# First layer: attention sums in the product with the values and a division on turned blocks; second layer: the MLP in products of halves

## Chip, cores and metric
One NeuronCore of a Trainium2 chip. The metric is the device time of one execution in microseconds (us), lower is better. TensorE's clock has two levels here, 1.2 and 2.4 GHz; the granted clock is given as a share of the higher one.

## What is computed
Two transformer blocks, one after the other, on x of 8 samples x 256 tokens x 256 features in fp32, each with its own modulation from a condition vector. Cut to what matters:

```python
# layer 0 (16 heads of 16)
h = modulate(rmsnorm(x), sh, sc)
q, k, v = split(h @ qkv_w.T)                  # q, k: rmsnorm per head, rotation
attn = softmax(q k^T * 16**-0.5)              # 256 x 256 per head
x = x + g * ((attn @ v) @ proj_w.T + proj_b)
h2 = modulate(rmsnorm(x), sh2, sc2)
x = x + g2 * ((silu(h2 @ w1.T) * (h2 @ w3.T)) @ w2.T)     # hidden 682
# layer 1 (16 heads of 64)
h = modulate(layernorm(x), sh, sc)
q, k, v = split(h @ W_qkv)
attn = softmax(q k^T * 64**-0.5)
x = x + g * ((attn @ v) @ W_out + b_out)
h2 = modulate(layernorm(x), sh2, sc2)
x = x + g2 * (gelu(h2 @ W1 + b1) @ W2 + b2)               # hidden 1024
```

## The kernel before
The work is cut into 16 passes: pass n below 8 (NB) is sample n in the first layer, pass n from 8 on is sample n - 8 in the second. Every engine has its own program, written out by hand: a loop over n from -2 to 17 and, in it, over eight steps u (UNITS). In a step an engine does a bit of several passes: n is in its attention, `b = n - 1` in projection, second norm and up product, `d = n - 2` in the down product, `e = n + 1` and `f = n + 2` in first norm, queries and keys. `first(m)` and `second(m)` keep an item for one layer only. Between engines there are only semaphores; `Count.at(n, k)` is the value that a semaphore has after k items of pass n. What waits in an engine's program holds up all that is behind it.

PSUM has six banks T0 to T5, taken in turn by `claim`, which waits until the bank's last tile is read (`free_at`), and two fixed banks: V for attention outputs, R for sums in the first layer and for projection, down product and a part of the up product in the second.

First layer: `scores` (L395) gives scores with queries in the partitions, whose row maxima VectorE takes (`maxima`, L1069); the maxima are turned and taken into a second score product with keys in the partitions (`scores_T`, L413 and L418), and ScalarE's `exps` (L819) makes weights that are not normalised. `weigh_first(n, g)` multiplies them for eight heads with the values into V (L433), and with a tile of ones and zeros (`oh0`) into R (L438), which gives each head's sum over the keys on the 16 partitions of that head. `keep_weighed` copies V to `osb` (ScalarE, L841), `normalise` takes the reciprocal of R's half (L1169) and multiplies (L1171), and `project_first` (L460) reads the result. `weigh_first(n, 0)` is at step 5, `weigh_first(b, 1)` at step 0; `normalise` at steps 6 and 1. VectorE also has the rotation, norms and scaling of heads, `gate_projected`, `gate_down` and `swiglu`.

Second layer: a unit is a pair of heads. At step u TensorE has the scores of unit u + 2 (`unit_scores`, L354), the weighing of unit u - 1 (L450), the turning of the weights of unit u (L365) and queries and keys of unit u + 3 (`unit_qk`, L342); VectorE has the division of unit u + 1 (`normalise_weights`, L1082 and L1087), the maxima of unit u + 2 (L1075, scaled by L1078), half of the turned weights (L1094) and the low half of unit u + 3 (`unit_heads`, L1100); ScalarE has the exponentials of unit u + 2 (L829). Products for queries, keys and values are already made of halves: a value x is split into high (rounded to fp32r) and low = x - high, and a product is high*high + low*high + high*low in three fp32r instructions. The up product (`hidden`, L488, steps 6 and 7 of b) and the down product (`down_second`, L505, steps 3 and 4 of d) are plain fp32, for which the trace has two instructions each. GpSimd has the powers of the norms (L675, L679), the additions to X (L687, L692, L698, L707), and the low half of the tokens (`low_tokens`, L719), which VectorE's `high_tokens` (L1109) precedes. The first-layer weights and those of the second share memory; the second's are split in twelve pieces while pass 7 and 8 run (`piece_at`).

## Time and profile before

| | |
|---|---|
| timed, median of 3 runs | 952.71 us (951.05 to 953.8) |
| profiled execution: own time / span | 951.9 us / 950.1 us |
| mean granted TensorE clock | 0.965 |
| busy: TensorE (PE) | 859.1 us, 90% |
| busy: its weight loads (PEld) | 665.9 us, 70% |
| busy: VectorE (DVE) | 614.1 us, 65% |
| busy: ScalarE (ACT) | 440.9 us, 46% |
| busy: GpSimd (POOL) | 140.5 us, 15% |
| chain that ended last | PE 77%, DVE 12%, ACT 5%, issue 4% |

The span is the time between the first and the last instruction on the chip; the execution's own time is a little longer. The share of an engine is an average over a first layer (up to about 390 us), a stretch in which both layers overlap (about 340 to 460 us) and a second layer. The ends of matmuls are modelled, so a call's length is best taken from one start to the next.

### The profile page before, as it was taken

To read this page: it belongs to the slowest core of one execution; us is meant where nothing else is said; L and a number is where in the kernel's file an instruction comes from. 1 tells how busy PE (TensorE), PEld (TensorE's weight loads), DVE (VectorE), ACT (ScalarE), POOL (GpSimd) and SP (SyncE) were. 2 spreads that over 40 slices of the span, in tenths; PEclk is the share of its full clock that TensorE was granted. 3 is DMA by queue.
4 is the path that set the end of the run, shared out by engine and by line. 5 is a ranking of instruction groups with operands and counts; after the bars stand their busy time and mean duration, and the time that the engine had idled before them with its cause. 6 is when DMAs were issued, how large, how long until landed. Compare 5 with 4: busy or idle time off the path is not lost.

```text
span 950.1 us, 17983 instructions
## 1 busy us (share of the span) xinstructions
PE 859.1 (90%) x6800; PEld 665.9 (70%) x6800; DVE 614.1 (65%) x1475; ACT 440.9 (46%) x1174; POOL 140.5 (15%) x137
## 2 busy tenths in 40 slices
PE   3747789999999997978999999999999999999997
PEld 1325556767677766657887778788787787887775
DVE  4785886978879664576566467566566665665610
ACT  1225435444443435344445545745647456556421
POOL 1221221112122011101100111001011110020111
PEclk8779899999999999989999999999999999999999
DMA  8240000000000000000001101001001010010000
GB/s 309 78 182 2 12 2 1 18 2 18 18 2 18 1 18 1 17 1 1 17 1 46 66 2 34 1 1 34 1 1 34 1 34 2 1 34 1 6 29 33
DMA packets 12549, 25.77 MB, mean 27 GB/s; under 512 B 2041, under 2 KB 7185, under 8 KB 11953
## 3 DMA queue, kind: packets, MB, share of 16 engines
q1 hardware_dynamic: 12464, 24.63, 7.7%
q8 instruction: 56, 0.92, 0.4%
q14 instruction: 29, 0.23, 0.1%
HBM read 22.46 MB, written 2.16 MB: 26 GB/s over the span
## 4 chain that ended last, share of the span: by engine, by line
PE 77%; DVE 12%; ACT 5%; issue 4%; POOL 0%; POOLq 0%; DVEq 0%
PE T L488 12%; PE T L342 9%; PE V L450 6%; PE T L365 6%; PE R L471 6%; PE T L354 6%; PE R L505 6%; PE T L384 5%; PE T L496 4%; PE T L321 3%; PE V L433 3%; DVE nm L1069 2%; PE R L438 2%; PE T L395 2%; PE T L460 2%
## 5 line engine op out<-in xcount | busy, mean ns | idle before, releaser
L829 ACT ACTIVATE pt<-T,negb 128x256 f32<-128x256 f32 x256 | 118.1, 476 | 55.9 <-DVE negb L1078 55.9
L488 PE MATMUL T<-h,ffn 128*128 128x256 f32 x576 | 134.3, 386 | 2.2 <-ACT pt L829 1.8
L1100 DVE TENSOR_TENSOR qk<-T,qk 128x512 fp32r<-128x512 f32 x64 | 44.3, 691 | 128.9 <-ACT qk L792 128.9
L841 ACT COPY osb<-V 128x256 f32<-128x256 f32 x80 | 29.9, 374 | 201.0 <-PE V L450 162.5
L488 PEld LDWEIGHTS T<-h,ffn 128*128 128x128 f32 x576 | 108.2, 192 | 18.4 <-issue 3.1
L342 PE MATMUL T<-hx,w_high 128*128 128x256 f32 x512 | 107.8, 293 | 4.7 <-ACT pt L829 2.5
L1069 DVE TENSOR_REDUCE nm<-T 128x2 f32<-128x512 f32 x128 | 79.4, 684 | 30.9 <-PE T L395 27.2
L819 ACT ACTIVATE pt<-T 128x512 f32<-128x512 f32 x128 | 66.1, 603 | 66.9 <-PE T L418 66.9
L1087 DVE TENSOR_SCALAR pt<-pt,rinv 128x256 f32<-128x256 f32 x256 | 94.5, 432 | 2.2
L1075 DVE TENSOR_REDUCE negm<-T 128x2 f32<-128x512 f32 x128 | 82.0, 681 | 16.0 <-PE T L354 15.9
L342 PEld LDWEIGHTS T<-hx,w_high 128*128 128x128 f32 x512 | 84.1, 191 | 5.2 <-issue 5.0
L354 PE MATMUL T<-qk 64*128 64x256 f32 x768 | 64.1, 299 | 17.9 <-DVE qk L1100 12.2
L354 PEld LDWEIGHTS T<-qk 64*128 64x128 f32 x768 | 51.3, 190 | 37.9 <-ACT qk L792 21.8
L365 PEld LDWEIGHTS T<-ident,pt 128*128 128x128 f32 x512 | 55.4, 142 | 25.3 <-issue 21.1
L342 PE MATMUL T<-hx,w_low 128*128 128x256 f32 x256 | 72.5, 283 | 0.0
L450 PE MATMUL V<-pt,area 128*64 128x256 f32 x512 | 71.0, 399 | 1.2 <-DVE pt L1094 1.2
L365 PE MATMUL T<-ident,pt 128*128 128x128 f32 x512 | 70.5, 281 | 0.0
L505 PE MATMUL R<-ffn,hact 128*128 128x256 f32 x256 | 57.7, 379 | 1.9 <-issue 1.0
L471 PE MATMUL R<-wo,osb 128*128 128x256 f32 x256 | 57.7, 379 | 0.5 <-issue 0.5
L1094 DVE COPY pt<-T 128x512 f32<-128x512 f32 x64 | 44.0, 687 | 20.1 <-PE T L365 20.1
L776 ACT ACTIVATE h<-T,ab 128x256 f32<-128x256 f32 x64 | 33.1, 576 | 49.4 <-PE T L313 49.4
L692 POOL TENSOR_TENSOR X<-X,pg 128x512 f32<-128x512 f32 x16 | 20.3, 1269 | 234.2 <-DVE pg L1181 234.2
(144 smaller groups left out, 1480.8 us busy)
## 6 DMA issues: line engine op xcount, KB each, us to landing
g<-gates SPq DMA_DIRECT2D x24, 256.0 KB, 3.4
w_raw<-in_W_qkv SPq DMA_DIRECT2D x1, 3072.0 KB, 10.1
X<-in_x SPq DMA_DIRECT2D x8, 256.0 KB, 10.5
ffn<-in_W SPq DMA_DIRECT2D x2, 1024.0 KB, 6.3
out<-X SPq DMA_DIRECT2D x8, 256.0 KB, 2.5
w_raw<-in_adaT SPq DMA_DIRECT2D x2, 768.0 KB, 5.8
w_raw<-in_W_mod SPq DMA_DIRECT2D x2, 768.0 KB, 8.1
wo<-in_W_out SPq DMA_DIRECT2D x1, 1024.0 KB, 12.2
```

Source lines behind the costliest of these rows:

```text
L342: ins = mm(bank[:, q * NTOK:(q + 1) * NTOK], w[:, k, c:c + P], hx[:, n % 2, x, k, :], start=(k + j == 0), stop=(k + j == FT + 1))
L354: ins = mm(banks[hh][0][:, t * NTOK:(t + 1) * NTOK], x[r, 0, t * P:(t + 1) * P], y[r, 1, :], start=(j == 0), stop=(j == 2))
L365: ins = tr(bank[:, kt * NTOK + t * P:kt * NTOK + (t + 1) * P], src[:, t * NTOK + kt * P:t * NTOK + (kt + 1) * P], ident[:, :])
L450: ins = mm(V[64 * hh:64 * hh + 64, 0:NTOK], vf[:, n % 2, kt, 64 * hd:64 * hd + 64], weight_T(hd)[:, kt * NTOK:(kt + 1) * NTOK], start=(kt ...
L471: ins = mm(R[:, t * D:(t + 1) * D], osb[:, o_tile(n, k), t * P:(t + 1) * P], wo[1][:, k, :], start=(k == 0), stop=(k == KO[1] - 1))
L488: ins = mm(bank[:, j * NTOK:(j + 1) * NTOK], ws[:, k, c:c + P], h2[:, k, :], start=(k == 0), stop=(k == FT - 1))
L505: ins = mm(R[:, t * D:(t + 1) * D], hact[:, k, t * P:(t + 1) * P], w2[1][:, k, :], start=(k == 0), stop=(k == HID[1] - 1))
L819: a.activation(prob(n, 2 * u + hh), bank[:, :], ACT.Exp, scale=SCALE[0]).then_inc(ex_ok.sem, 1)
L829: ins = a.activation(weight(n, 2 * u + hh)[:, c], bank[:, c], ACT.Exp, bias=negb[:, u % 2, hh, t:t + 1], scale=SCALE[1], accum_out=rsum[:, ...
L1069: v.tensor_reduce(nm[:, u // 4, :, col], bank[:, :].rearrange("p (t k) -> p t k", t=TT), AX.X, ALU.max, negate=True).then_inc(max_ok.sem, 1)
L1075: ins = v.tensor_reduce(negm[:, hh, :], bank[:, :].rearrange("p (t k) -> p t k", t=TT), AX.X, ALU.max, negate=True)
L1087: ins = v.tensor_scalar(x, x, rinv1[:, u % 2, hh, t:t + 1], None, ALU.mult)
```

## The change
First layer: the tile of values `vz` now holds 16 columns of values and 16 of ones for each head. One product per head gives 16 rows of weighed values and 16 of sums; the heads of a group go to the two halves of a bank, V for g = 0 and R for g = 1, and the products with `oh0` are gone. `normalise` turns the bank in blocks of 32x32 on VectorE (to `vt`), takes 16 reciprocals for each partition, multiplies (to `vd`) and turns back into `osb`. ScalarE's copy of V is gone. Second layer: W1, W2, h2 and the hidden values are split into halves, and both products take three fp32r instructions each. VectorE splits h2 (`halve_tokens2`), makes the high half of the hidden values (`high_hidden`) and now the low half of the tokens too (`halve_tokens`); GpSimd makes the low half of the hidden values (`low_hidden`). From n = 8 on GpSimd first waits in each step for VectorE's division of that step (`after_division`), `spread2` is one step later, and on VectorE `norm2` moves from ahead of the division to behind `unit_heads`. W1 is loaded earlier, to the memory of `vz`; the tiles share memory in another way.

```diff
             def weigh_first(n, g):
-                pe.wait_ge(o_ok.sem, o_ok.at(n, g))
-                pe.wait_ge(ot_ok.sem, ot_ok.at(n - 1, g + 1))
+                pe.wait_ge(vt_ok.sem, vt_ok.at(n - 1, g + 1))
+                bank = (V, R)[g]
                 for hh in range(2):
                     for kt in range(TT):
                         for q in range(4):
                             hd = 8 * g + 2 * q + hh
-                            mm(V[32 * q:32 * q + 32, 0:NTOK], vz[:, n % 2, kt, hd, :], prob(n, hd)[:, kt * NTOK:(kt + 1) * NTOK],
-                               start=(hh + kt == 0), stop=(hh + kt == 2))
-                for hh in range(2):
-                    for kt in range(TT):
-                        for q in range(4):
-                            ins = mm(R[32 * q:32 * q + 32, g * NTOK:(g + 1) * NTOK], oh0[:, hh, :], prob(n, 8 * g + 2 * q + hh)[:, kt * NTOK:(kt + 1) * NTOK],
-                                     start=(hh + kt == 0), stop=(hh + kt == 2))
+                            ins = mm(bank[32 * q:32 * q + 32, hh * NTOK:(hh + 1) * NTOK], vz[:, n % 2, kt, hd, :],
+                                     prob(n, hd)[:, kt * NTOK:(kt + 1) * NTOK], start=(kt == 0), stop=(kt == TT - 1))
...
+            def hidden_second(n, i):
+                if n == NB:
+                    pe.wait_ge(wl1_ok, 4)
+                pe.wait_ge(h2l_ok.sem, h2l_ok.at(n, 1))
...
+                        for e, (w, x) in enumerate([(w1_high, 0), (w1_low, 0), (w1_high, 1)]):
+                            ins = mm(bank[:, j * NTOK:(j + 1) * NTOK], w[:, k, c:c + P], h2x[:, x, k, :], start=(k + e == 0), stop=(k + e == FT + 1))
...
             def down_second(n, t):
-                    pe.wait_ge(a_ok.sem, a_ok.at(n, 4))
+                    pe.wait_ge(al_ok.sem, al_ok.at(n, 4))
                 for k in range(HID[1]):
-                    ins = mm(R[:, t * D:(t + 1) * D], hact[:, k, t * P:(t + 1) * P], w2[1][:, k, :], start=(k == 0), stop=(k == HID[1] - 1))
+                    for e, (x, w) in enumerate([(hact_high, w2_high), (hact_low, w2_high), (hact_high, w2_low)]):
+                        ins = mm(R[:, t * D:(t + 1) * D], x[:, k, t * P:(t + 1) * P], w[:, k, :], start=(k + e == 0), stop=(k + e == HID[1] + 1))
...
+            def after_division(n, u):
+                pool.wait_ge(pn_ok.sem, pn_ok.at(n, 2 * u + 2))
+
+            def low_hidden(n, i):
+                pool.wait_ge(ah_ok.sem, ah_ok.at(n, i + 1))
+                g.tensor_tensor(hact_low[:, 2 * i:2 * i + 2, :], hact[:, 2 * i:2 * i + 2, :], hact_high[:, 2 * i:2 * i + 2, :].bitcast(F32), ALU.subtract).then_inc(al_ok.sem, 1)
...
+            def halve_tokens2(n):
+                dve.wait_ge(h2_ok.sem, h2_ok.at(n, 2))
+                v.tensor_copy(h2x[:, 0, :, :], h2[:, :, :]).then_inc(h2h_ok.sem, 1)
+                dve.wait_ge(h2h_ok.sem, h2h_ok.at(n, 1))
+                v.tensor_tensor(h2x[:, 1, :, :], h2[:, :, :], h2x[:, 0, :, :].bitcast(F32), ALU.subtract).then_inc(h2l_ok.sem, 1)
...
             def normalise(n, g):
                 dve.wait_ge(av_full.sem, av_full.at(n, g + 1))
-                dve.wait_ge(o_ok.sem, o_ok.at(n, g + 1))
-                to = osb[:, o_tile(n, g), :]
-                v.reciprocal(rinv[:, :], R[:, g * NTOK:(g + 1) * NTOK]).then_inc(rc_ok.sem, 1)
+                v.transpose(vt[:, :], (V, R)[g][:, :]).then_inc(vt_ok.sem, 1)
+                dve.wait_ge(vt_ok.sem, vt_ok.at(n, g + 1))
+                blocks = vt[:, :].rearrange("p (h b c) -> p b h c", h=2, c=32)
+                r = rinv[:, :].rearrange("p (b h) -> p b h", h=2)
+                v.reciprocal(r, blocks[:, :, :, 16]).then_inc(rc_ok.sem, 1)
                 dve.wait_ge(rc_ok.sem, rc_ok.at(n, g + 1))
-                v.tensor_tensor(to, to, rinv[:, :], ALU.mult).then_inc(ot_ok.sem, 1)
+                v.tensor_tensor(vd[:, :].rearrange("p (b h c) -> p b h c", h=2, c=16), blocks[:, :, :, 0:16], bcast(r, 3, 16), ALU.mult).then_inc(dv_ok.sem, 1)
+                dve.wait_ge(dv_ok.sem, dv_ok.at(n, g + 1))
+                v.transpose(osb[:, o_tile(n, g), :], vd[:, :]).then_inc(ot_ok.sem, 1)
...
+        piece1_at = {(NB, 6): [0], (NB, 7): [1], (NB + 1, 0): [2], (NB + 1, 1): [3]}
+        piece2_at = {(NB + 2, 1): [0, 1], (NB + 2, 2): [2, 3]}
```

VectorE's program of the second layer, from the end of step 4 to step 6 of a pass, before (L1037 is the second norm, L1191 the gating of the down product):

```order
L1017 BN_STATS stat<-X 128x6 x2
L1020 COPY held<-mhalf 128x1
L1022 BN_AGGR aggr<-stat 128x2 x2
L1030 TENSOR_SCALAR msq<-aggr 128x2
L1037 TENSOR_SCALAR xn<-X,aggr,rstd 128x256 x2
L1082 RECIPROCAL rinv<-rsum 128x4
L1087 TENSOR_SCALAR pt<-pt,rinv 128x256 x4
L1075 TENSOR_REDUCE negm<-T 128x2 x2
L1078 TENSOR_SCALAR negb<-negm 128x4
L1094 COPY pt<-T 128x512
L1100 TENSOR_TENSOR qk<-T,qk 128x512
L1191 TENSOR_TENSOR dg<-R,g 128x512
```

The same program after the change, from step 5 on (L1064 is the norm, L1109 and L1114 the division, L1102 the maxima, L1127 the splitting, L1243 the gating):

```order
L1109 RECIPROCAL rinv<-rsum 128x4
L1114 TENSOR_SCALAR pt<-pt,rinv 128x256 x4
L1102 TENSOR_REDUCE negm<-T 128x2 x2
L1105 TENSOR_SCALAR negb<-negm 128x4
L1121 COPY pt<-T 128x512
L1127 TENSOR_TENSOR qk<-T,qk 128x512
L1064 TENSOR_SCALAR xn<-X,aggr,rstd 128x256 x2
L1243 TENSOR_TENSOR dg<-R,g 128x512
L1109 RECIPROCAL rinv<-rsum 128x4
L1114 TENSOR_SCALAR pt<-pt,rinv 128x256 x4
L1144 CAST h2x<-h 128x512
L1146 TENSOR_TENSOR h2x<-h,h2x 128x512
```

The norm has moved from ahead of step 5's division to behind its splitting, and the two instructions that split h2 stand between step 6's division and its maxima.

GpSimd's program for one pass in the second layer, before, starting at step 1 (powers L675 and L679, additions to X, low half of the tokens L719):

```order
L675 TENSOR_TENSOR rstd<-msq,mhalf 128x2
L687 TENSOR_TENSOR X<-X,g 128x512
L692 TENSOR_TENSOR X<-X,pg 128x512
L719 TENSOR_TENSOR hx<-h,hx 128x512
L679 TENSOR_TENSOR rstd<-msq,mhalf 128x2
L707 TENSOR_TENSOR X<-X,dg 128x512
L698 TENSOR_TENSOR X<-X,g 128x512
```

After the change, starting at step 0:

```order
L739 TENSOR_TENSOR hact_low<-hact,hact_high 128x512 x2
L691 TENSOR_TENSOR rstd<-msq,mhalf 128x2
L703 TENSOR_TENSOR X<-X,g 128x512
L739 TENSOR_TENSOR hact_low<-hact,hact_high 128x512 x2
L708 TENSOR_TENSOR X<-X,pg 128x512
L695 TENSOR_TENSOR rstd<-msq,mhalf 128x2
L723 TENSOR_TENSOR X<-X,dg 128x512
L714 TENSOR_TENSOR X<-X,g 128x512
```

The low half of the tokens has left GpSimd, four low halves of the hidden values have come in, two at step 0 and two at step 1.

## Rows read from the trace of the kernel before

**Rows 1.** Busy time: stretch, length, then PE, PEld, DVE, ACT, POOL (count), clock, DMA

```profile
661.64:673.83 12.19, 12.19 (x84) 10.19 (x82) 4.76 (x11) 11.85 (x32) 0.00 (x0) 1.00 0.00 0
650.00:700.00 50.00, 48.90 (x357) 39.95 (x357) 32.66 (x77) 29.46 (x84) 5.87 (x5) 1.00 0.07 17
202.75:223.46 20.71, 20.58 (x248) 14.95 (x241) 19.78 (x48) 7.00 (x15) 4.05 (x5) 1.00 0.06 21
```

**Rows 2.** Groups of instructions: line, engine, tiles, count | busy us, mean ns | idle before

```profile
L1094 DVE COPY pt<-T 128x512 f32<-128x512 f32 x64 | 44.0, 687 | 20.1 <-PE T L365 20.1
...
L438 PE MATMUL R<-pt,oh 128*32 128x256 f32 x512 | 30.5, 379 | 0.0
...
L1169 DVE RECIPROCAL rinv<-R 128x256 f32<-128x256 f32 x16 | 28.0, 1749 | 1.1 <-ACT osb L841 1.1
...
L1082 DVE RECIPROCAL rinv<-rsum 128x4 f32<-128x4 f32 x64 | 10.8, 169 | 0.8 <-ACT pt L829 0.8
...
L1171 DVE TENSOR_TENSOR osb<-osb,rinv 128x256 f32<-128x256 f32 x16 | 6.8, 426 | 0.5
```

**Rows 3.** The chain that ended last, two pieces: start us, us, what

```profile
703.26 3.45 PE R L505 x16
709.66 1.44 PE T L342 x12
```

**Rows 4.** Timeline of TensorE, one first-layer pass: start us, us, instruction [idle before]

```profile
185.27 0.50 PE L413 MATMUL T<-nmT,sel 32*128 32x512 f32 x4
...
201.91 0.74 PE L395 MATMUL T<-qk_even 32*128 32x256 f32 x16
...
217.78 0.51 PE L413 MATMUL T<-nmT,sel 32*128 32x512 f32 x4
...
220.44 1.91 PE L438 MATMUL R<-pt,oh 128*32 128x256 f32 x32
...
222.28 0.74 PE L395 MATMUL T<-qk_even 32*128 32x256 f32 x16
...
226.60 0.50 PE L413 MATMUL T<-nmT,sel 32*128 32x512 f32 x4
```

**Rows 5.** Timeline of VectorE, the maxima of steps 5, 7 and 1

```profile
202.75 2.48 DVE L1069 TENSOR_REDUCE nm<-T 128x2 f32<-128x512 f32 x4 [3.19 <-PE T L395]
...
215.16 2.47 DVE L1069 TENSOR_REDUCE nm<-T 128x2 f32<-128x512 f32 x4
...
223.50 2.48 DVE L1069 TENSOR_REDUCE nm<-T 128x2 f32<-128x512 f32 x4
```

**Rows 6.** Timeline, waits around sum calls in passes 0, 6, 7 and 8

```profile
104.84 2.48 DVE L1069 TENSOR_REDUCE nm<-T 128x2 f32<-128x512 f32 x4 [1.64 <-PE T L395]
...
344.41 0.69 DVE L1105 TENSOR_TENSOR w_low<-w_raw,w_high 128x512 fp32r<-128x512 f32 x1 [3.55 <-ACT w_high L796]
...
370.60 0.69 DVE L1105 TENSOR_TENSOR w_low<-w_raw,w_high 128x512 fp32r<-128x512 f32 x1 [5.46 <-ACT w_high L796]
...
398.05 0.59 ACT L837 COPY pt<-T 128x512 f32<-128x512 f32 x1 [6.09 <-PE T L365]
```

**Rows 7.** Instructions of L1087: duration ns min/median/max, first and last start

```profile
L1087 DVE TENSOR_SCALAR pt<-pt,rinv x256: 340/348/1453, 384.6 to 902.8; 128x256 f32<-128x256 f32 x128
```

**Rows 8.** Timeline of the second layer, around the scores and GpSimd

```profile
654.46 1.27 POOL L698 TENSOR_TENSOR X<-X,g 128x512 f32<-128x512 f32 x1 [1.91 <-DMA g<-gates]
654.71 1.05 DVE L1078 TENSOR_SCALAR negb<-negm 128x4 f32<-128x4 f32 x1
...
674.66 0.98 PE L354 MATMUL T<-qk 64*128 64x256 f32 x12 [0.44 <-issue]
...
713.46 0.69 DVE L1100 TENSOR_TENSOR qk<-T,qk 128x512 fp32r<-128x512 f32 x1 [1.89 <-ACT qk L792]
...
714.26 0.97 PE L354 MATMUL T<-qk 64*128 64x256 f32 x12
```

**Rows 9.** Timeline of TensorE in pass 1, a call behind waits

```profile
128.43 5.38 PE L488 MATMUL T<-h,ffn 128*128 128x256 f32 x16 [0.40 <-issue]
```

More of the change, by code:

```diff
@@ L475, in hidden @@
             def hidden(n, i):
[L476 to L477 removed]
+                pe.wait_ge(ffn_in[0], 16 * 3)
                 pe.wait_ge(h2_ok.sem, h2_ok.at(n, 2))
[L479 removed]
+                bank, full = claim(pe, "hid", n, i)
+                for j in range(2):
+                    c = (2 * (i // 2) + j) * P
+                    for k in range(FT):
+                        ins = mm(bank[:, j * NTOK:(j + 1) * NTOK], (w1[0], w3)[i % 2][:, k, c:c + P], h2[:, k, :], start=(k == 0), stop=(k == FT - 1))
+                ins.then_inc(full, 1)
+            def hidden_second(n, i):
+                if n == NB:
+                    pe.wait_ge(wl1_ok, 4)
+                pe.wait_ge(h2l_ok.sem, h2l_ok.at(n, 1))
+                if i == 0:
                     bank, full = R, hid_full.sem
@@ L743, in _ @@
                             add_projected(m)
-                        for m in second(e):
-                            low_tokens(m)
-                        for m in passes(b):
+                        for m in first(b):
                             spread2(m)
                     if u == 5:
+                        for m in second(b):
+                            spread2(m)
                         for m in first(f):
@@ L759, in _ @@
                             add_down(m)
+                    if u < 2:
+                        for m in second(d):
+                            low_hidden(m, 2 * u)
+                            low_hidden(m, 2 * u + 1)
         @block.scalar
@@ L908, in _ @@
                     if u == 5:
-                        for m in first(n):
-                            keep_weighed(m, 0)
                         for m in second(b):
@@ L1218, in _ @@
                             normalise_weights(m, w)
+                    if u == 6:
+                        for m in second(b):
+                            halve_tokens2(m)
                     for m, w in unit_at(n, u + 2):
@@ L1226, in _ @@
                             unit_heads(m, w)
+                    if u == 5:
+                        for m in second(b):
+                            norm2(m)
                     for m, w in unit_at(n, u + 5):
```

133 lines of the change are left out of this document (73 added, 60 removed).

## The prediction
> **What bounds the kernel now.** I read the busy time by stretch first, then the groups of instructions, then the chain that ended last, then single stretches of the timeline on TensorE and VectorE. The reader should see that TensorE looks full everywhere (48.90 of 50 us in the second layer, 20.58 of 20.71 in the first) [rows 1], and that this doesn't settle the question: its ends are modelled, so a full TensorE may still stand a few tenths before each call. What decides is how late the other engines are behind it.
>
> In the first layer a pass takes 41.3 us (L413 of step 2 at 185.27 and at 226.60) [rows 4]. VectorE is busy for 19.78 of the 20.71 us from the step-5 maxima to the step-1 maxima [rows 1], without one wait in between, and the step-0 scores (L413) start at 217.78, just after the step-7 maxima end at 215.16 + 2.48 = 217.64 [rows 4, 5]. So in this half of a pass VectorE is nearly as late as TensorE. In the other half VectorE waits 3.19 us for the step-5 scores [rows 5]. In the second layer the step is a loop of TensorE scores, VectorE maxima, ScalarE exponentials and the splitting of queries and keys. At 674.66 the scores start after 0.44 us of idling [rows 8].
>
> **Removed from the first layer: the products for the sums.** L438 has 512 instructions, 30.5 us of busy time [rows 2]. Start to start one call of 32 takes 222.28 - 220.44 = 1.84 us [rows 4], and there are 16 calls: 29.4 us of TensorE. The calls for the values stay as long as they are (32 instructions of 256 columns).
>
> **The turned division.** Before, VectorE spends 1.75 us in a reciprocal of 256 elements and 0.43 in a multiplication [rows 2], 2.2 us with the gap. After: a transposition of 512 elements out of PSUM, a reciprocal of 16, a multiplication of 256, a transposition of 256. No row shows a transposition. Its cheap bound is a plain copy or multiplication of the same size (0.69 and 0.43 us), its dear bound two passes over the data (1.37 and 0.85) [rows 2]. The reciprocal of 4 took 0.17 and that of 256 took 1.75 [rows 2], so 16 come to 0.17 + 12 x 1.58 / 252 = 0.24. The sum is 0.69 + 0.24 + 0.43 + 0.43 = 1.79, 1.85 with two more gaps: VectorE gains about 0.35 us a call. With the dear bound it is 3.0, a loss of 0.8. I take the copy's price, since the moved elements are the same and one to one.
> The Trainium skill (VectorE: DVE Perf Modes, The three transpose paths) gives 311 ns for a 128x128 transposition on VectorE; scaled by columns that would be an estimate of 1.24 and 0.62 us, and the division would be about 0.3 us longer than now instead of 0.35 shorter. No row here shows it.
>
> **What that is worth in the first layer.** For a steady pass, from the step-5 scores (201.91) to the step-2 scores (226.60) TensorE needs 24.69 us now and 24.69 - 3.68 = 21.0 without two sum calls. VectorE's chain for the same stretch starts with the maxima at 202.75 and ends with the step-1 maxima at 223.50 + 2.48 = 225.98 [rows 4, 5]; it contains one division and loses 0.35 us: 225.63, and scores_T can start at about 225.75. So the pass gets 0.85 to 0.9 us shorter and not 3.7: after the change TensorE waits for VectorE at steps 0 and 2. The work in front of that wait is VectorE's head norms, rotation, scaling and gating, which the change leaves alone. Four passes (2 to 5) look like this: **-3.6 us**.
> In passes 0 and 1 the gaps are wider. In pass 0 VectorE waits 1.64 us for the scores that stand behind a sum call [rows 6], plus 0.35 for one division: -2.0. Pass 1 as a steady one: -0.9. Together **-2.9**.
> Passes 6 and 7 have no head work for a later pass. At 344.41 VectorE has stood 3.55 us, for a ScalarE copy that is queued behind the keeping of V, which waits for the sum call [rows 6]; that copy of V is gone too. There both sum calls count, less 0.3 for the norm that the turned tile waits for: -3.4, and -0.4 for the division before the projection. In pass 7 VectorE waits 5.46 us for the same pair [rows 6]: -1.8, and the last sum call (step 0 of pass 8) stands straight ahead of the turning of the weights for which ScalarE waits 6.09 us [rows 6]: -1.8. One more division: -0.4. Together **-7.8**.
>
> **Second layer, products of halves.** A call of 16 plain fp32 instructions takes 3.45 us, 12 of halves take 1.44 [rows 3]: 0.216 and 0.120 us each. A product is two of the first or three of the second: 0.431 against 0.360. With 16 up and 16 down products that is 2.28 us a pass on TensorE, 0.57 for each of the four steps (3, 4, 6, 7) that hold them; times eight 18 us. I go through the steps:
> - Step 3: the loop is ready well before TensorE, so all of the 0.57 comes: **-0.57**.
> - Steps 4 to 6: halving the tokens on VectorE adds one subtraction (about 0.65). The norm (L1037) moves behind the splitting of step 5, which takes it off the chain ahead of the maxima, but the turned tile of h2 (L313), which TensorE has between the values and the next scores, must then wait for it. Working along: the splitting (L1100 at 713.46) comes at about 712.55, ends at 713.15, the norm ends at 713.85, L313 takes 0.45, the scores start at 714.4, against 714.26 now [rows 8]. TensorE alone would have been there at 713.1. At step 6 the halving of h2 (0.42 + 0.69) stands ahead of the maxima; against it the weights' division no longer meets GpSimd. I put the sum of the three steps at **0**, with -1.0 and +0.8 as its ends.
> - Step 7 to step 0: ScalarE is busy for 11.85 of 12.19 us with exponentials, gelus and table loads [rows 1], and the scores at 674.66 wait for what comes out at its end [rows 8]. The 0.57 of step 7 is lost; **-0.1** is left.
> - Step 1: two casts of hact (0.35 each) stand ahead of the division, which in turn no longer takes the blocked 1.45 us (its median is 0.348) [rows 7]; GpSimd then starts its power and its 1.3 us addition behind the division, and these now lie over the little scaling of the maxima (L1078). That a GpSimd addition holds such an instruction is seen at 654.71: 1.05 us instead of 0.17, while L698 runs from 654.46 to 655.73 [rows 8]. Working along: **+0.5** (0 to +1.1).
> The Trainium skill (SBUF — State Buffer, SBUF: two separate sides) calls the port pair that VectorE and GpSimd share an exclusive lock: whoever starts first keeps it for the whole instruction. By that rule the trace agrees (1.05 for 0.17), and it speaks against the change: four more GpSimd subtractions a pass hold the port, each for about 1.27 us.
> Sum: -0.17 a pass, six passes (10 to 15): **-1.0 us** where TensorE's books say -13.7. The four subtractions of hact on GpSimd (1.27 each as its other additions) end before step 3 needs them; uncovered they would cost 5 us a pass.
>
> **Once only.** W1 and W2 are halved in eight pieces: ScalarE 0.64 and VectorE 0.77 each (as the pieces of the first weights), some 11 us. Six fall into steps with 1 us or more to spare, the pairs at steps 1 and 2 of pass 10 not quite: **+2.0**. The W1 transfer starts some ten steps before its use and is hidden. **Tail:** behind the last attention nothing but TensorE's chain runs; two down calls of 32 and one up (3 x 1.14 us), against them the halving of h2 (1.1) and the last cast and subtraction (about 0.9): **-1.4**.
>
> **Sum:** -3.6 - 2.9 - 7.8 - 1.0 + 2.0 - 1.4 = -14.7 on the profiled execution's 951.9 us: 937.2. The three timed runs have their median at 952.71, 0.8 higher, so **938.0** to compare with them.
>
> **Rivals.**
> - The TensorE savings land: 29.4 + 18 us, 904 us. Against it stands that VectorE has no wait in its 20.7 us [rows 1]. Half of it is possible, if VectorE's stretch is looser than it looks (transpositions cheaper than a copy, instructions meeting GpSimd less): 915 to 928. Chance 0.15.
> - The transpositions are dear (half way to the dear bound, +0.6 us, or all the way, +1.15; 16 calls, some 10 of them on the chain): 944 to 950 us. Chance 0.15.
> - The clock. TensorE will stand some 1.5 us twice in a first-layer pass. In pass 1 a call of 16 took 5.38 us [rows 9] instead of some 3.6 (3.45 from start to start, as in rows 3): part of it ran at 1.2 GHz, right behind short waits. One such drop a pass, where nothing covers it, would cost 1.8 us in four to six passes: 945 to 949. The Trainium skill (TensorE: Matmul & The Clock Gate, A second HAM failure mode: psum-queue depth-cycling) says that small idle gaps between groups of matmuls, if they come often, let the clock swing between its levels; by that rule this case would come. The full clock in all three stretches of rows 1, short waits included, speaks against it. Chance 0.1.
> - Slower: VectorE, ScalarE and GpSimd, not TensorE, set the second layer. Each pass gets 3.5 us more of VectorE and 3.8 net of GpSimd. If the GpSimd additions at steps 1 and 6 block the chain twice each (4 x 1.27 us less what is blocked now, about 2), a pass costs 3 us more than forecast: 7 x 3 = 21, 959 us. It decides from 14.7 / 7 = 2.1 us a pass on. Chance 0.12. Near the point of balance (within 0.3%, 2.9 us, about what a measurement can tell here): 0.07.
>
> **How the numbers follow.** Forecast 0.41 (931 to 944), dear transpositions 0.15, clock 0.1, half the TensorE savings 0.15, no change 0.07, slower 0.12. The range 922 to 952 leaves out the far end of the first rival and most of the slower case: some 0.2. Faster 0.81, same 0.07, slower 0.12.
>
> **What the new profile would show.** First-layer passes of about 40.4 us, TensorE idle before L413's successor at steps 0 and 2 with VectorE's maxima as releaser; transpositions near 0.7 and 0.43 us; passes 6 and 7 shorter by 3 us and more. In the second layer 63.5 us a pass, the up and down calls of 24 instructions at 2.9 us, waits in front of the scores of steps 6, 7, 1 and 2. I am wrong if first-layer passes fall under 39 us (VectorE wasn't the bound), or if a second-layer pass leaves 62.5 to 64.5 us.

## The result, and the profile after

| | before | after |
|---|---|---|
| median beside each other | 953.25 us (951.05 to 954.02, 4 runs) | 944.07 us (943.71 to 946.64, 4 runs) |
| ratio | | 0.991, 95% interval 0.989 to 0.994 |
| profiled execution: own time / span | 951.9 / 950.1 us | 946.64 / 944.9 us |
| mean granted TensorE clock | 0.965 | 0.953 |

9.2 us faster. The forecast was 14.7 us faster, to 938.0, in a range of 922 to 952; the time lies in the range, and several terms of the sum do not hold. All runs were in the fast state, and the profiled execution after is the longest of its four, 2.6 us above their median. The first page after, busy times and then the chain that ended last:

```profile
PE 827.1 (88%) x6544; PEld 654.2 (69%) x6544; DVE 626.0 (66%) x1568; ACT 437.5 (46%) x1150; POOL 171.2 (18%) x161
...
PE 61%; DVE 21%; ACT 8%; issue 6%; DMA 1%; DVEq 0%; POOL 0%; POOLq 0%; ACTq 0%
```

TensorE lost 32 us of busy time and the kernel lost 9. On the chain TensorE went from 77% to 61% and VectorE from 12% to 21%; a DMA has appeared with 1%. To see where the time went, the span is cut at three calls that both kernels have; their starts stand in the chain (here of the kernel after: the last queries-and-keys call of the first layer, the first projection of pass 8, and the last up call of pass 15):

```profile
278.93 3.63 PE T L329 x8
...
474.39 3.45 PE R L476 x16
...
920.91 2.93 PE R L503 x12
```

The stretches, all read in profiled executions:

| us | before | after | early W1 (first experiment) |
|---|---|---|---|
| to the last first-layer queries and keys | 281.02 | 278.93 | 278.06 |
| from there to the first projection of pass 8 | 196.25 | 195.46 | 184.29 |
| from there to the last up call | 452.82 | 446.52 | 446.64 |
| from there to the end | 20.0 | 24.0 | 21.4 |

**First layer.** A steady pass is now 278.93 - 238.39 = 40.54 us from call to call, and was 41.34. TensorE's timeline of one such pass after the change, its first call and all its waits, and then the one wait of the same pass before:

```profile
197.80 3.70 PE L329 MATMUL T<-w_first,h 128*128 128x512 f32 x8
201.43 0.75 PE L403 MATMUL T<-qk_even 32*128 32x256 f32 x16
...
214.61 1.97 PE L487 MATMUL T<-h,ffn 128*128 128x256 f32 x8 [0.85 <-DVE dg L1243]
217.00 0.50 PE L421 MATMUL T<-nmT,sel 32*128 32x512 f32 x4 [0.43 <-DVE nm L1096]
...
225.34 0.50 PE L421 MATMUL T<-nmT,sel 32*128 32x512 f32 x4 [1.18 <-DVE nm L1096]
...
230.92 0.75 PE L403 MATMUL T<-qk_odd 32*128 32x256 f32 x16 [0.44 <-DVE qk_odd L1210]
```

```profile
232.21 0.74 PE L395 MATMUL T<-qk_odd 32*128 32x256 f32 x16 [0.44 <-DVE qk_odd L1163]
```

2.9 us of waiting, all released by VectorE, where there were 0.44: this is where most of the saved TensorE time of 3.7 us a pass went. The division, by its groups (count | busy, mean ns | idle before), answers to L1169 and L1171 in [rows 2]:

```profile
L1215 DVE STREAM_TRANSPOSE vt<-V 128x512 f32<-128x512 f32 x8 | 5.7, 708 | 0.0
L1219 DVE RECIPROCAL rinv<-vt 128x16 f32<-128x16 f32 x16 | 4.1, 254 | 0.6
L1221 DVE TENSOR_TENSOR vd<-vt,rinv 128x256 f32<-128x256 f32 x16 | 6.8, 425 | 0.6
L1223 DVE STREAM_TRANSPOSE osb<-vd 128x256 f32<-128x256 f32 x16 | 7.1, 445 | 0.6
```

**Between the layers.** SP's queue, and what waited for its transfer (timeline, other instructions left out; two transfers of gates, then W1, then ScalarE, VectorE and TensorE):

```profile
445.25 0.69 DVE L1243 TENSOR_TENSOR dg<-T,g 128x512 f32<-128x512 f32 x1 [3.86 <-PE T L511]
445.97 0.32 SPq L665 DMA_DIRECT2D g<-gates  x1
446.38 0.38 SPq L674 DMA_DIRECT2D g<-gates  x1
446.81 0.42 SPq L661 DMA_DIRECT2D vz<-in_W  x1
453.62 0.62 ACT L827 CAST w_high<-vz 128x512 fp32r<-128x512 f32 x1 [12.03 <-DMA vz<-in_W]
454.27 0.69 DVE L1136 TENSOR_TENSOR w_low<-vz,w_high 128x512 fp32r<-128x512 f32 x1 [8.33 <-ACT w_high L827]
...
458.93 3.32 PE L487 MATMUL T<-h,ffn 128*128 128x256 f32 x7 [7.61 <-ACT pt L861]
```

W1 is issued only at 446.81, because SP's program has it behind the gates of the pass before, and those wait for the end of a gating (L1243 at 445.25). ScalarE already stands at its first cast of W1 (12.03 us), VectorE behind it (8.33), the exponentials that share ScalarE's queue come late, and TensorE stands 7.61 us.

**Second layer.** A pass is 711.26 - 648.70 = 62.56 us (up call to up call). The kernel before has passes of two lengths: three of 63.6 to 63.75 us, and the last two of 63.04. Here are the steps of one pass, from one score call to the next, for both kernels and for four that come below:

| step, us | 1 | 2 | 3 | 4 | 5 | 6 | 7 | 0 | pass |
|---|---|---|---|---|---|---|---|---|---|
| before | 8.06 | 7.82 | 8.27 | 7.83 | 7.60 | 8.39 | 7.89 | 7.74 | 63.60 |
| before, last two | 8.05 | 7.83 | 8.27 | 7.83 | 7.60 | 7.83 | 7.89 | 7.74 | 63.04 |
| after, and early W1 | 8.34 | 7.83 | 7.70 | 7.25 | 8.36 | 7.93 | 7.31 | 7.83 | 62.55 |
| plain MLP | 7.84 | 7.83 | 8.27 | 7.83 | 7.79 | 7.84 | 7.89 | 7.74 | 63.03 |
| plain MLP, no GpSimd wait | 8.04 | 7.83 | 8.28 | 7.83 | 7.79 | 7.83 | 7.89 | 7.74 | 63.23 |
| halves, norm back | 8.34 | 7.83 | 7.70 | 7.25 | 8.74 | 8.46 | 7.30 | 7.85 | 63.47 |
| halves, no GpSimd wait | 10.77 | 9.43 | 7.82 | 7.25 | 8.36 | 8.06 | 7.30 | 9.43 | 68.42 |

The change takes 0.57 to 0.58 us from each of the steps 3, 4 and 7, which hold a product of halves, and adds to steps 5 and 1. The score calls around step 7, before (first two) and after:

```profile
659.03 0.98 PE L354 MATMUL T<-qk 64*128 64x256 f32 x12 [0.49 <-issue]
...
666.92 0.97 PE L354 MATMUL T<-qk 64*128 64x256 f32 x12
```

```profile
652.20 0.98 PE L362 MATMUL T<-qk 64*128 64x256 f32 x12 [0.62 <-issue]
...
659.51 0.98 PE L362 MATMUL T<-qk 64*128 64x256 f32 x12
```

The two lengths before differ at step 6 alone. In the three long passes the scaling of the maxima (L1078) meets GpSimd's addition L698, as in [rows 8], and takes 1.05 to 1.17 us. In the last two the addition, which waits for a transfer of gates, starts just behind it:

```profile
782.05 0.17 DVE L1078 TENSOR_SCALAR negb<-negm 128x4 f32<-128x4 f32 x1
...
782.15 1.27 POOL L698 TENSOR_TENSOR X<-X,g 128x512 f32<-128x512 f32 x1 [2.27 <-DMA g<-gates]
```

The weights' division has the same median as in [rows 7], but its long instances are gone (longest 1.18 us, and was 1.45). Its group before and after:

```profile
L1087 DVE TENSOR_SCALAR pt<-pt,rinv 128x256 f32<-128x256 f32 x256 | 94.5, 432 | 2.2
...
L1114 DVE TENSOR_SCALAR pt<-pt,rinv 128x256 f32<-128x256 f32 x256 | 73.9, 352 | 2.3
```

**Tail.** From the last split of h2 to the last down product (timeline of four engines, then windows over the up and the down call: busy times of PE, PEld, DVE, ACT, POOL, then the granted clock):

```profile
920.16 0.69 DVE L1146 TENSOR_TENSOR h2x<-h,h2x 128x512 fp32r<-128x512 f32 x1
920.91 0.58 PE L503 MATMUL R<-h2x,w_high 128*128 128x256 f32 x1 [2.76 <-DVE h2x L1146]
...
928.29 0.84 ACT L888 ACTIVATE hact<-T,b1c 128x256 f32<-128x256 f32 x2 [0.60 <-PE T L503]
928.61 1.26 POOL L739 TENSOR_TENSOR hact_low<-hact,hact_high 128x512 fp32r<-128x512 f32 x1 [0.36 <-DVE hact_high L1150]
929.16 1.00 DVE L1150 CAST hact_high<-hact 128x512 fp32r<-128x512 f32 x1 [0.63 <-ACT hact L888]
930.24 1.26 POOL L739 TENSOR_TENSOR hact_low<-hact,hact_high 128x512 fp32r<-128x512 f32 x1 [0.36 <-DVE hact_high L1150]
931.55 0.58 PE L522 MATMUL R<-w_high,hact_high 128*128 128x256 f32 x1 [3.36 <-POOL hact_low L739]
```

```profile
920.90:924.30 3.40, 3.39 (x17) 3.40 (x18) 0.00 (x0) 0.37 (x1) 1.28 (x1) 0.57 0.24 78
...
931.50:940.10 8.60, 8.55 (x48) 8.40 (x48) 0.00 (x0) 0.00 (x0) 0.00 (x0) 0.65 0.00 0
```

TensorE stands 2.76 us for the split of h2 and 3.36 us for the last subtraction, and both calls behind these waits run partly at 1.2 GHz. That is not so each time. In the early-W1 kernel the same wait has the full clock behind it, and its tail is 2.6 us shorter, 1.3 at the up call and 1.3 at the down call:

```profile
908.99 0.39 PE L503 MATMUL R<-h2x,w_high 128*128 128x256 f32 x1 [2.76 <-DVE h2x L1146]
```

```profile
908.99:912.39 3.40, 3.40 (x28) 3.40 (x29) 0.43 (x1) 1.00 (x3) 1.52 (x2) 1.00 0.24 81
```

### The profile page after: what moved, and what is told of

It is laid out like the page before. It is cut to its first block, busy times and chain, and to the rows that moved or that the text cites. A ratio compares the mean times of both kernels' runs of the same rounds, so it can differ in the third digit from the quotient of the medians.

```text
span 944.9 us, 17563 instructions
## 1 busy us (share of the span) xinstructions
PE 827.1 (88%) x6544; PEld 654.2 (69%) x6544; DVE 626.0 (66%) x1568; ACT 437.5 (46%) x1150; POOL 171.2 (18%) x161
## 4 chain that ended last, share of the span: by engine, by line
PE 61%; DVE 21%; ACT 8%; issue 6%; DMA 1%; DVEq 0%; POOL 0%; POOLq 0%; ACTq 0%
PE T L350 7%; PE R L476 6%; PE V L455 6%; PE T L362 5%; PE T L373 5%; PE T L487 5%; DVE nm L1096 4%; PE T L503 4%; PE R L522 4%; ACT pt L861 3%; PE T L329 3%; PE T L392 3%; PE T L511 2%; ACT pt L851 2%; DVE negm L1102 2%
## 5 line engine op out<-in xcount | busy, mean ns | idle before, releaser
L1127 DVE TENSOR_TENSOR qk<-T,qk 128x512 fp32r<-128x512 f32 x64 | 44.3, 691 | 122.1 <-ACT qk L819 122.1
L487 PE MATMUL T<-h,ffn 128*128 128x256 f32 x384 | 93.0, 394 | 11.7 <-ACT pt L861 7.9
L873 ACT COPY osb<-V 128x256 f32<-128x256 f32 x64 | 24.2, 378 | 150.2 <-PE V L455 150.2
L487 PEld LDWEIGHTS T<-h,ffn 128*128 128x128 f32 x384 | 73.0, 196 | 25.0 <-issue 14.1
L1102 DVE TENSOR_REDUCE negm<-T 128x2 f32<-128x512 f32 x128 | 82.0, 682 | 9.4 <-PE T L362 9.2
L1114 DVE TENSOR_SCALAR pt<-pt,rinv 128x256 f32<-128x256 f32 x256 | 73.9, 352 | 2.3
L708 POOL TENSOR_TENSOR X<-X,pg 128x512 f32<-128x512 f32 x16 | 20.4, 1273 | 229.0 <-DVE pt L1114 153.8
L739 POOL TENSOR_TENSOR hact_low<-hact,hact_high 128x512 fp32r<-128x512 f32 x32 | 40.5, 1283 | 85.1 <-DVE pt L1114 74.4
```

Of the source, the lines that this page charges most:

```text
L487: ins = mm(bank[:, j * NTOK:(j + 1) * NTOK], (w1[0], w3)[i % 2][:, k, c:c + P], h2[:, k, :], start=(k == 0), stop=(k == FT - 1))
L1102: ins = v.tensor_reduce(negm[:, hh, :], bank[:, :].rearrange("p (t k) -> p t k", t=TT), AX.X, ALU.max, negate=True)
L1114: ins = v.tensor_scalar(x, x, rinv1[:, u % 2, hh, t:t + 1], None, ALU.mult)
L1127: v.tensor_tensor(low.rearrange("p q c -> p (q c)"), bank_of("q1", n, u)[:, :], high.bitcast(F32).rearrange("p q c -> p (q c)"), ALU.subtr ...
```

## The experiments

All medians are beside runs of the kernel before at 952.4 to 953.7 us. Theory A is the prediction's: VectorE bounds the first-layer pass. The rivals were that TensorE's savings land, and that the second layer loses.

**W1 one pass earlier in SP's program.**

```diff
                 for m in passes(n - 1):
-                    if m == NB:
+                    if m == NB - 1:
                         sp.wait_ge(av_full.sem, av_full.at(NB - 1, 2))
                         sp.dma_start(w1[1], ins["W1"]...)
```

> The changed kernel with one line moved: SyncE issues the load of W1 one pass earlier in its program, behind the same semaphore (last weighing of pass 7), so ahead of the waits for the gating of pass 6. Theory A (the load starts at 446.8 us because it is queued behind two transfers that wait for gates, and ScalarE, then TensorE for 7.6 us, stand for it): 935 to 938 us, 6 to 9 us less than the changed kernel's 944. Theory B (the loss in passes 8 and 9 is the splitting of W1 itself on ScalarE and VectorE): 942 to 944 us.

Measured: **932.88 us** (ratio 0.979, 0.977 to 0.981), 11.2 below the kernel after. SP's queue:

```profile
382.69 0.33 SPq L661 DMA_DIRECT2D vz<-in_W  x1
...
443.44 0.32 SPq L665 DMA_DIRECT2D g<-gates  x1
```

The transfer starts 64 us earlier, and the stretch between the layers takes 184.29 us instead of 195.46: 11.2 us, as much as the medians differ by (table above). The profiled executions differ by 3.5 us more, 0.9 in the first layer and 2.6 in the tail, which the moved line does not touch. The late W1 cost 11 us, and it was one line.

**Each first-layer weighing product twice.** On the kernel after: `weigh_first` runs its 32 instructions two times, which puts the 29.4 us of TensorE that the change removed back without any other part of it.

```diff
+                for again in range(2):
                     for hh in range(2):
                         for kt in range(TT):
                             for q in range(4):
```

> The changed kernel with each first-layer weighing product made twice into the same bank (the second overwrites the first), that is 16 x 1.84 = 29 us of TensorE put back and nothing else. Theory A (after the change VectorE, not TensorE, bounds the steady first-layer passes, with some 3 us of slack on TensorE in each): steady passes 40.5 -> 41.3 us, and in all +10 to +14 us, most of it in passes 0 and 6 to 8: 954 to 958 us. Theory B (TensorE bounds them): +29 us, 973 us.

Measured: **954.04 us** (1.0007, 0.9994 to 1.0019), 10.0 more than the kernel after. A steady pass takes 41.17 us (197.93 to 239.09), 0.6 more than 40.55, for 3.7 us more of TensorE:

```profile
202.16 3.66 PE L442 MATMUL V<-pt,vz 128*32 128x256 f32 x64
...
218.09 3.66 PE L442 MATMUL R<-pt,vz 128*32 128x256 f32 x64
```

So 3.0 of the 3.7 us are hidden behind VectorE in the steady passes, and of the four waits above only the 0.44 us is left. Against the profiled execution of the kernel after, pass 0 takes 1.6 us more and the stretch between the layers 201.05 instead of 195.37 us: there the sum call was on the path, as the prediction has it.

**No wait of GpSimd for the division.** On the kernel after, the four lines with `after_division` are left out.

```diff
-                    if n >= NB:
-                        for m, w in unit_at(n, u + 1):
-                            after_division(m, w)
```

> The changed kernel without GpSimd's wait for VectorE's division. Theory A (the wait only moves GpSimd's additions from the division onto the next small instruction; my forecast): 943 to 946 us. Theory B (keeping GpSimd off the division is what took 1.1 us off each second-layer pass, where 0.2 was forecast): 949 to 953 us, second-layer passes of 63.3 us and more, and the division's mean back from 352 to over 400 ns.

Measured: **978.37 us** (1.026, 1.024 to 1.028), 34 us more than the kernel after, far beyond what either theory gave. A pass takes 797.36 - 728.97 = 68.4 us. One step 1 of it (VectorE's division is L1111):

```profile
751.20 4.21 DVE L1111 TENSOR_SCALAR pt<-pt,rinv 128x256 f32<-128x256 f32 x4
751.27 1.42 POOL L703 TENSOR_TENSOR X<-X,g 128x512 f32<-128x512 f32 x1
752.64 2.61 POOL L739 TENSOR_TENSOR hact_low<-hact,hact_high 128x512 fp32r<-128x512 f32 x2
...
760.07 1.04 PE L362 MATMUL T<-qk 64*128 64x256 f32 x12 [2.86 <-DVE qk L1124]
```

Four scalings that take 1.15 us together take 4.21: three GpSimd instructions of 4 us in a row lie over them, and TensorE stands 2.86 us behind them. By the table of steps the loss is at steps 0, 1 and 2 (1.6, 2.4 and 1.6 us). The Trainium skill (SBUF — State Buffer, SBUF: two separate sides) calls the port pair of VectorE and GpSimd an exclusive lock held for a whole instruction. By that rule the trace agrees: 4.21 us for 1.15.

**The second layer's MLP in plain fp32.** On the kernel after: the up and down products as before, W1, W2, h2 and the hidden tile not split, the GpSimd wait kept. W1 is then not cast, so its lateness does not matter either.

```diff
-                        for e, (w, x) in enumerate([(w1_high, 0), (w1_low, 0), (w1_high, 1)]):
-                            ins = mm(..., w[:, k, c:c + P], h2x[:, x, k, :], ...)
+                        ins = mm(..., w1[1][:, k, c:c + P], h2[:, k, :], ...)
...
-                    for e, (x, w) in enumerate([(hact_high, w2_high), (hact_low, w2_high), (hact_high, w2_low)]):
+                    ins = mm(..., hact[:, k, t * P:(t + 1) * P], w2[1][:, k, :], ...)
```

> The changed kernel with the second layer's up and down products in plain fp32 as before, without the splitting of W1, W2, h2 and the hidden values on VectorE, ScalarE and GpSimd; all else as changed. ScalarE then never waits for W1. Theory A (halves are worth next to nothing in a steady pass, since the other engines set it): 935 to 938 us, the changed kernel less the wait for W1. Theory B (halves are worth the 1.1 us a pass that was gained): 942 to 945 us, second-layer passes of 63.5 us.

Measured: **933.94 us** (0.9795, 0.978 to 0.981). That is the early-W1 kernel within 1.1 us: all the halving of the MLP, 18 us of TensorE, is worth about 1 us. Passes take 63.03 us against 62.56 with halves (0.47 each), and the tail is 20.0 against 21.4. The table of steps shows how: halves take 0.57 us from each of the steps 3, 4 and 7, and give back 0.57 at step 5, 0.09 at steps 6 and 0 each and 0.50 at step 1, where two casts stand ahead of the division.

**The same without the wait.** Both edits, so that of the change in the second layer only the place of the norm (with its power one step later) and the low half of the tokens remain. These two are still changed, so the "nothing of the second" in the text below does not hold.

> The first layer changed, and nothing of the second: up and down products in plain fp32 as before, no splitting of W1, W2, h2 and the hidden tile, and GpSimd without its waits for the division. Theory A (GpSimd's additions meet the weights' division, and the wait behind the division alone makes a second-layer pass shorter: with plain products and the wait a pass took 63.03 us, without both it took 63.7 in the kernel before): passes of 63.7 us again, 7 x 0.65 = 4.5 us more than the 933.9 of the kernel with plain products and the wait: 938.5 us. Rival (the wait is worth something only beside the four GpSimd subtractions of the halves, and the 0.65 us come from the order of the step): 934 us, passes of 63.0. Either way the first layer alone accounts for at least 14 us of the gain.

Measured: **937.39 us** (0.983, 0.9815 to 0.985), passes of 767.52 - 704.28 = 63.24. The wait is worth 0.2 us a pass with plain products, all of it at step 1, not 0.65, and 5.8 with halves. The kernel as a whole lost 3.5 us; 2.2 of it lie between the first projection of pass 8 and the last up call, the rest was not located. In three passes the scaling of the maxima meets GpSimd's addition again (1.03 to 1.22 us), and step 6 takes 7.85 to 8.04 us there, where the kernel before took 8.4. The chain there is almost TensorE alone (here the shares of the stretch from 640 to 770):

```profile
by line: PE T L350 18.4%; PE T L373 12.6%; PE V L455 12.5%; PE T L362 11.4%; PE R L518 10.6%; PE R L476 10.6%; PE T L501 8.7%; PE T L392 8.6%; PE R L501 4.0%; PE T L321 1.7%; issue 0.9%
```

**The second norm back in front of the division.** On the early-W1 kernel: `norm2` of the second layer and GpSimd's `spread2` where they were before.

```diff
                         for m in first(b):
-                            spread2(m)            # u == 4
-                        for m in second(b):
-                            spread2(m)            # u == 5
+                        for m in passes(b):
+                            spread2(m)            # u == 4
...
+                    if u == 5:
+                        for m in second(b):
+                            norm2(m)
                     for m, w in unit_at(n, u + 1):
                         for m in second(m):
                             normalise_weights(m, w)
```

> Made from the kernel with the early W1 transfer (932.9 us, second-layer passes of 62.56 us). In the second layer the second norm stands ahead of step 5's division again, as in the kernel before, and GpSimd's power for it one step earlier. What is open: with plain products and no GpSimd wait a second-layer pass still took 63.24 us against 63.7 before, so 0.46 us a pass come from what is left of the change there, the norm's new place and the low half of the tokens on VectorE instead of GpSimd. Theory N (the norm's place): passes of about 63.0, 6 or 7 x 0.46 = 3 us more, 936 us. Theory G (the GpSimd subtraction that is gone): 932.9 us, passes of 62.56.

Measured: **941.23 us** (0.987, 0.985 to 0.989), 8.4 more than early W1, passes of 63.49 us. The place of the norm and of its power counts for 0.93 us a pass beside the halves, 0.4 at step 5 and 0.5 at step 6, twice what was expected. VectorE, in front of step 5's division:

```profile
691.74 0.73 DVE L1062 TENSOR_SCALAR xn<-X,aggr,rstd 128x256 f32<-128x256 f32 x2 [0.82 <-POOL rstd L695]
692.60 1.14 DVE L1112 TENSOR_SCALAR pt<-pt,rinv 128x256 f32<-128x256 f32 x4
```

Here 0.82 us of waiting for GpSimd's power and 0.73 of norm stand in front of division and maxima. Behind the splitting they cost less: step 5 takes 8.36 us and not 8.74.

**First layer: two scalings of the norm to ScalarE, first try.** On the early-W1 kernel. `norm2` of the first layer leaves VectorE's step 5 and is done by ScalarE. As built, the edit took the line `if u == 5:` out with it, so VectorE's head sums and head norms, which stand behind it, were also done at step 4, in front of the step-5 maxima.

```diff
# VectorE
-                    if u == 5:
-                        for m in first(b):
-                            norm2(m)
                         for m in first(f):
                             head_sums(m, 0)
...
# ScalarE, step 5
+                for t in range(TT):
+                    ins = a.activation(xn2[:, t, :], X[:, n % NB, t, :], ACT.Identity, scale=rstd2[:, t:t + 1])
```

> Made from the kernel with the early W1 transfer (932.9 us). In the first layer the second norm's two scalings (0.61 us on VectorE) are done by ScalarE, which has waits of 2 to 5 us in every step of a first-layer pass. Theory A (VectorE's chain from the step-5 maxima to the step-1 maxima sets the first-layer pass): a steady pass goes from 40.53 to about 39.9 us, six to eight passes, 4 us: 929 us. Rival B (TensorE or the round trip through ScalarE bounds the pass now that the sum products are gone): 932.9 us, passes of 40.5. Rival C (the scalings in ScalarE's queue delay the tanh or the exponentials behind them): 934 to 937 us.

Measured: **951.11 us** (0.998, 0.9966 to 0.9987), passes of 44.35 us instead of 40.55. This says nothing on the scalings; it shows what 6 us of VectorE work in front of the maxima cost. TensorE, then the windows around that call:

```profile
255.03 0.80 PE L421 MATMUL T<-nmT,sel 32*128 32x512 f32 x4 [4.25 <-DVE nm L1106]
```

```profile
250.00:256.00 6.00, 1.75 (x28) 1.15 (x24) 5.55 (x17) 0.15 (x1) 0.76 (x1) 0.74 0.00 0
256.00:262.00 6.00, 6.00 (x36) 5.16 (x30) 4.10 (x11) 3.24 (x7) 0.00 (x0) 0.69 0.00 0
```

TensorE stands 4.25 us, and the clock is at 1.2 GHz in part of the stretch behind.

**The same with the last pass's subtractions on VectorE** (the next experiment's edit).

> The two edits together on the early W1 transfer: second norm of the first layer scaled by ScalarE, last pass's subtractions on VectorE. If both theories hold they add up, as they touch different stretches: 926 to 928 us. If neither: 932.9 us.

Measured: **950.24 us** (0.9966, 0.995 to 0.998). The same misplaced head sums are in it; 0.9 us less, as the tail edit gives by itself.

**The last pass's subtractions on VectorE.** On the early-W1 kernel, for pass 15 alone:

```diff
             def high_hidden(n, i):
                 v.tensor_copy(hact_high[...], hact[...]).then_inc(ah_ok.sem, 1)
+                if n == PASSES - 1:
+                    dve.wait_ge(ah_ok.sem, ah_ok.at(n, i + 1))
+                    v.tensor_tensor(hact_low[...], hact[...], hact_high[...], ALU.subtract).then_inc(al_ok.sem, 1)
```

> Made from the kernel with the early W1 transfer (932.9 us). In the last pass alone the four subtractions of the hidden tile (1.27 us each on GpSimd, one behind each cast) are done by VectorE, each right behind its cast. Theory A (the tail is longer than before by the casts and subtractions that stand between the last gelu and the down product: from the last gelu's end at 915.94 to the down product at 918.41 us): 0.35 + 0.70 us instead of 2.47, the down product 1.3 us earlier, and if the wait is short enough for the clock to stay up another 1 to 1.5 us: 930.2 to 931.6 us, the stretch from the last up call to the end 18.7 to 20.1 instead of 21.4. Rival (the wait of TensorE is set by something else, as the gelus): 932.9 us.

Measured: **931.95 us** (0.977, 0.975 to 0.979), 0.9 less than early W1, which is within what the runs scatter. The profiles are clearer: the last stretch of the table takes 20.4 to 20.5 us in the three kernels with this edit, and 21.4 to 24.0 in the seven that leave the subtractions to GpSimd. In the profile the last gelu pair starts 3.31 us ahead of the down product in the one (915.10 to 918.41) and 2.08 us in the other (915.76 to 917.84), but the product behind it took 7.53 instead of 7.28 us, with part of it at the lower clock all the same. The casts take 0.43 us again; beside GpSimd they took up to 1.04.

**The scalings on ScalarE, as meant.**

```diff
                     if u == 5:
-                        for m in first(b):
-                            norm2(m)
                         for m in first(f):
                             head_sums(m, 0)
```

> Made from the kernel with the early W1 transfer (932.9 us), and the edit that the kernel of 951 us was meant to be: ScalarE does the two scalings of the first layer's second norm (0.61 us of VectorE, which stand between its step-5 maxima and the head sums), and VectorE's order is otherwise untouched; in the 951 us kernel the head sums and norms had also moved in front of the step-5 maxima. Theory A (VectorE's chain from the step-5 to the step-1 maxima sets the first-layer pass): a steady pass goes from 40.53 to about 39.9 us, 3 to 4 us in all: 929 us. Rival B (TensorE or the round trip through ScalarE bounds the pass): 932.9 us, passes of 40.5.

Measured: **930.9 us** (0.977, 0.975 to 0.979). A steady pass takes 40.02 us (three in a row: 156.26, 196.29, 236.30, 276.33) against 40.55. Taking 0.61 us off VectorE makes the pass 0.53 us shorter:

```profile
252.53 1.97 PE L487 MATMUL T<-h,ffn 128*128 128x256 f32 x8 [0.36 <-DVE dg L1253]
```

The wait that was 0.85 us in this place is now 0.36. With the doubled product, this is theory A from both sides: 3.7 us on TensorE move a steady pass by 0.6, 0.6 us on VectorE move it by 0.5.

**That and the tail.** The two edits just shown, on the early-W1 kernel.

> The same with the last pass's subtractions of the hidden tile on VectorE (931.95 us without the norm's move): if both hold, 928 us; if the norm's move is worth nothing, 932 us.

Measured: **929.84 us** (0.976, 0.974 to 0.977), the fastest of all: 14.2 us under the kernel after, 23.9 under before.

## Why the prediction was right or wrong, step by step

- **Steady first-layer passes: right.** 0.85 to 0.9 us were forecast, 0.80 came (41.34 to 40.54), and the two experiments above show why. Of the 2.9 us that TensorE waits, 1.6 stand at the places named (steps 0 and 2, behind the maxima). The 0.85 at step 7, behind a gating, was not named.
- **The turned division: right.** 0.69, 0.24, 0.43, 0.43 were taken; 0.71, 0.25, 0.43, 0.45 came. The dear transpositions did not come. The estimate of 1.24 and 0.62 us was scaled by columns from the 311 ns of the Trainium skill (VectorE: DVE Perf Modes, The three transpose paths), a bf16 figure, and the measured 0.71 and 0.45 decide. It is the scaling that fails: from 256 to 512 columns the measured time grows by 0.26 us, and carried on down to 128 columns that makes 0.31 us (an estimate from these two rows, one of which reads PSUM).
- **First passes: pass 0 right, pass 1 lost.** Up to the last first-layer queries and keys lie passes 0 to 4, for which -2.9 and three steady passes, -5.6, were forecast. From the second such call on -4.6 us came in the kernel after and -3.2 with early W1. The steady passes gave 2.4. Pass 0 gave 1.7 to 1.8 of its 2.0. Pass 1 gave 0.7 in the one and cost 0.9 in the other. There TensorE's wait for the maxima has grown, from 1.29 to 2.73 us, and the granted clock of the pass fell, from 0.96 to 0.91 and 0.88, before (first line) and after:

```profile
135.10 0.50 PE L413 MATMUL T<-nmT,sel 32*128 32x512 f32 x4 [1.29 <-DVE nm L1069]
```

```profile
135.80 0.80 PE L421 MATMUL T<-nmT,sel 32*128 32x512 f32 x4 [2.73 <-DVE nm L1096]
```

- **Passes 6 to 8: too small, then hidden.** -7.8 for the hand-over and -0.9 for pass 5 were forecast. With W1 in time the stretch is 12.0 us shorter, 3.3 more. Why is argued only in part (each sum call had a queue behind it on two engines), and stays open.
- **"The W1 transfer starts some ten steps before its use and is hidden": the step that failed.** It leaves out what is queued ahead of the transfer in SP's program: the transfer started 6.8 us before its first cast. Cost 11.2 us, which is more than the whole miss. [rows 6] show how ScalarE's casts of weights hold up what is behind them; the same was true here.
- **The pieces of W2: mis-sized.** +2.0 were put on two pairs at steps 1 and 2 of pass 10. That pass takes 62.64 us, 0.1 more than the next. (The prediction lets six pieces fall into other steps; by the diff it is four, and four in the two pairs.)
- **Second-layer passes: too small.** -0.17 a pass was forecast; -1.0 to -1.2 came in three passes and -0.5 in two, and -2.4 from pass 8 to pass 9, which the sum left out: 6.3 us up to the last up call.
  By steps, against the long passes before: step 3 was put at -0.57 and gave -0.57. Steps 4 to 6 were put at 0 and gave -0.3; against the last two passes before they gave +0.3, within the -1.0 and +0.8 that were named as ends. Step 7 to step 0 was put at -0.1, with ScalarE as the reason why "the 0.57 of step 7 is lost", and gave -0.5: the 0.57 came whole. Step 1 was put at +0.5 and gave +0.3. So the mis-sized term is step 7 to step 0. The gain of 0.46 at step 6 is there only against the long passes, in which VectorE met GpSimd's addition, and that depends on when a transfer lands.
  That the halves would give little of their 2.28 us of TensorE was right (0.47). And the effects are not a sum: undoing the norm's move beside halves costs 0.93, the wait is worth 0.2 without halves and 5.8 with them.
- **Tail: wrong sign.** -1.4 forecast; +1.4 with early W1, +4.0 in the profiled execution of the kernel after. The short up and down calls were counted, and of the splitting about 2 us, but not that GpSimd's subtractions also stretch VectorE's casts (0.43 us alone) to 1.00, and not that the call behind a wait can run partly at 1.2 GHz.
- **Rivals.** TensorE's savings landed between the layers, and at three steps of a second-layer pass, where other steps took most of them back. The slower case needed GpSimd to block the chain, and the wait for the division kept that away: without it the case came with 34 us. The clock, as a loss in the steady passes, did not come: four waits of 0.43 to 1.18 us a pass left it at 1.00. The Trainium skill (TensorE: Matmul & The Clock Gate, A second HAM failure mode: psum-queue depth-cycling) has small idle gaps that come often let the clock swing; these passes do not show it. In pass 1 and in the tail, behind waits of 2.7 us and more, the clock did fall, though not each time.

Against the forecast the stretches of the profiled executions stand thus: +3.5 up to the last first-layer queries and keys, +11.2 for W1, -3.3 for the rest of the hand-over, -7.3 for the second layer with the pieces of W2, +5.4 for the tail. That is 9.5 us of missing gain there, and 5.5 in the medians. The time came near the forecast because terms cancel, not because each held.

## What to carry to other kernels

For a transfer, read the queue that issues it: the start is set by the waits of everything ahead of it there, not by its place in a loop. Ahead of costing a faster engine's savings, test which engine bounds the stretch from both sides, by adding work to the one that was relieved and by taking a little from the other. Where VectorE and GpSimd share a step, keep every GpSimd instruction of full tile size behind VectorE's critical one by a wait. Compare loops step by step and over several passes, since one pass can hold a meeting that the next does not. And look at the last pass by itself, since what is hidden in a loop stands open there.

## What the runs showed of the hardware that was not expected

- A 32x32-blocked transposition on VectorE costs what a copy does: 0.71 us for 128x512 out of PSUM (the copy L1094 took 0.687), 0.445 for 128x256 out of SBUF (the multiplication L1221 of that size took 0.425).
- Three GpSimd instructions in a row (4.0 us) stretched four VectorE scalings from 1.15 to 4.21 us, and GpSimd's own first was stretched from 1.27 to 1.42: the loss is almost all VectorE's.
- The same wait does not always have the same clock behind it. All ten profiled kernels with halves have a TensorE wait of 2.76 us ahead of the last up call. The granted clock of the 3.4 us behind it was 1.00 in six of them, 0.69 in the one without GpSimd's wait, and 0.50 to 0.57 in three (the kernel after, the doubled products, the norm back).
- 48 matmuls behind a wait of 3.36 us took 8.62 us at 0.65, where the same call one pass earlier took 5.99; in the early-W1 kernel, behind 3.40 us, they took 7.28.
- One GpSimd addition that meets VectorE's scaling of 128x4 (1.05 to 1.17 us instead of 0.17) goes with a longer step: the three passes of the kernel before that have it take 0.56 to 0.7 us more than the two that don't, all of it at step 6. That the meeting is the cause is argued from the rows, not tested by itself.
